# First keys, masks and values of two attentions are requested during the expert layer ahead of them

## What was changed

The raising of the counters moves. TensorE raises `_sc` and `_o` before the expert layer ahead, and VectorE raises `_scfree` there. SyncE's program is unchanged: it reaches the attention's loads once it has issued all chunk loads of the expert layer (and, in layer 2, the loads of the projection weights). It can then issue keys 0, mask 0, keys 1, mask 1 and values 0 at once; keys 2 wait for the scores of batch 0 as before.

```diff
@@ TensorE
             pe.wait_ge(sem("w_ready"), w_count("l1r"))
+            pe.sem_inc(sem("l2a_sc"), 2)
+            pe.sem_inc(sem("l2a_o"), 2)
             ffn(FFN1)
@@ TensorE, in single()
-                pe.sem_inc(sem(name + "_sc"), 2)
-                pe.sem_inc(sem(name + "_o"), 2)
                 scores(0, 0, 1)
@@ TensorE
             pe.wait_ge(sem("w_ready"), w_count("l2r"))
+            pe.sem_inc(sem("l3a_sc"), 2)
+            pe.sem_inc(sem("l3a_o"), 2)
             ffn(FFN2)
@@ VectorE
             router("l1r", FFN1)
+            dve.sem_inc(sem("l2a_scfree"), 2)
             ffn(FFN1)
@@ VectorE, in single()
-                dve.sem_inc(sem(name + "_scfree"), 2)
                 dve.sem_inc(sem(name + "_ofree"), 1)
@@ VectorE
             router("l2r", FFN2)
+            dve.sem_inc(sem("l3a_scfree"), 2)
             ffn(FFN2)
```

## What the kernel has to compute

```python
# layer 2
K = k_cache.at[:, past:].set(K_new); V = v_cache.at[:, past:].set(V_new)
scores = jnp.einsum('bqe,bke->bqk', Q, K) * scale + attention_mask
attn = jax.nn.softmax(scores, axis=-1)
out = jnp.einsum('bqk,bke->bqe', attn, V)
# layer 3
scores = jnp.einsum('bsd,bmd->bsm', hidden_states, memory_tokens) * scale
scores = jnp.where(memory_mask[:, None, :], scores, -1e30)
out = jnp.einsum('bsm,bmd->bsd', jax.nn.softmax(scores, axis=-1), memory_tokens)
```

## Baseline

| | |
|---|---|
| median of 3 executions | 1395.01 us (1393.45 to 1398.57) |
| the profiled execution | 1397.7 us |
| its span | 1396.0 us |
| TensorE busy | 1037.7 us (74%) |
| VectorE / ScalarE / GpSimd busy | 832.7 (60%) / 507.3 (36%) / 315.5 us (23%) |
| chain that ended last, by engine | PE 41%, DVE 16%, issue 6%, DMA 5% |
| of it, loads of values (`sb_arena<-in_ctxB`) | 4% |
| one load of keys / of values in layers 2 and 3 | 1444 KB / 1536 KB, median 10.9 / 12.8 us from issue to landing |

### One profiled run, no edit

The page is one execution under the profiler, slowest core; times in us unless marked ns, Lnnn a source line. Parts: engine busy times, 40 slices in busy tenths (PEclk is TensorE's granted clock), DMA queues, the critical chain, the costliest instruction groups (busy, mean ns, idle before and its releaser), DMA issues.

```text
span 1396.0 us, 24842 instructions
## 1 busy us (share of the span) xinstructions
PE 1037.7 (74%) x8868; PEld 836.1 (60%) x8868; DVE 832.7 (60%) x1435; ACT 507.3 (36%) x1138; POOL 315.5 (23%) x446
## 2 busy tenths in 40 slices
PE   0123259999698988787896796799629999859947
PEld 0122259999656666555665694455429999735536
DVE  6788825666676766566673454343475666657744
ACT  2133324444245555455564341122203444313212
POOL 2234522222132322232221330000203222100011
PEclk9856569999959989798998698999759999979968
DMA  9777469711026656656500020797001111068501
GB/s 326 224 200 211 96 163 177 159 56 56 12 77 143 131 114 145 137 108 131 111 3 25 23 71 0 246 315 275 31 0 46 56 56 56 23 250 299 199 8 31
DMA packets 45546, 167.32 MB, mean 120 GB/s; under 512 B 9832, under 2 KB 16360, under 8 KB 39320
## 3 DMA queue, kind: packets, MB, share of 16 engines
q1 hardware_dynamic: 45464, 166.16, 43.5%
HBM read 144.44 MB, written 21.71 MB: 119 GB/s over the span
## 4 chain that ended last, share of the span: by engine, by line
PE 41%; DVE 16%; issue 6%; DMA 5%; ACT 2%; POOL 1%; DVEq 1%; SPq 0%; ACTq 0%; PEldq 0%; POOLq 0%
PE ps L821 38%; DVE sb_mx L1442 5%; DMA sb_arena<-in_ctxB 4%; DVE sb_hlo L1361 3%; DVE sb_sg L1349 1%; PE ps L856 1%; ACT sb_sg L684 1%; DVE sb_stat L1175 1%; PE ps L1119 1%; POOL sb_rstd L496 1%; PE ps L951 1%; DVE sb_x L1385 0%; DMA sb_arena<-in_ctxT 0%; DVE sb_arena L1311 0%; PE ps L879 0%
## 5 line engine op out<-in xcount | busy, mean ns | idle before, releaser
L1442 DVE TENSOR_REDUCE sb_mx<-ps 100x1 f32<-100x482 f32 x384 | 225.4, 651 | 115.2 <-PE ps L821 112.8
L821 PE MATMUL ps<-sb_arena 128*100 128x256 f32 (+9 forms) x660 | 192.7, 447 | 112.5 <-DMA sb_simb<-in_sim 50.4
L821 PEld LDWEIGHTS ps<-sb_arena 128*100 128x100 f32 (+3 forms) x660 | 110.6, 177 | 190.1 <-issue 102.0
L510 POOL TENSOR_TENSOR sb_wlo<-sb_wraw,sb_whi 128x512 fp32r<-128x512 f32 (+1 forms) x122 | 125.2, 1028 | 351.4 <-ACT sb_whi L659 351.4
L821 PE MATMUL ps<-sb_arena,sb_tail 96*100 96x482 bf16 x384 | 145.8, 441 | 35.9 <-DVE sb_mx L1442 18.6
L821 PE MATMUL ps<-sb_xhi,sb_whi 128*128 128x400 f32 x472 | 166.9, 354 | 3.5 <-ACT sb_Wb L648 1.8
L821 PE MATMUL ps<-sb_xlo,sb_whi 128*128 128x400 f32 x472 | 165.8, 351 | 0.0
L821 PE MATMUL ps<-sb_xhi,sb_wlo 128*128 128x400 f32 x472 | 165.1, 350 | 0.0
L1349 DVE TENSOR_TENSOR sb_sg<-sb_sg,sb_Wb 128x400 f32<-128x400 f32 x108 | 63.0, 583 | 149.6 <-ACT sb_sg L684 149.6
L821 PE MATMUL ps<-sb_tail,sb_arena 97*128 97x100 bf16 (+3 forms) x2304 | 139.9, 233 | 11.1 <-issue 8.5
L821 PEld LDWEIGHTS ps<-sb_tail,sb_arena 97*128 97x128 bf16 (+3 forms) x2304 | 123.3, 107 | 27.8 <-issue 13.5
(11 more groups left out here) (192 smaller groups left out, 1704.9 us busy)
## 6 DMA issues: line engine op xcount, KB each, us to landing
sb_arena<-in_ctxB SPq DMA_DIRECT2D x16, 1536.0 KB, 12.8
sb_arena<-in_ctxT SPq DMA_DIRECT2D x16, 1444.0 KB, 10.9
sb_wraw<-in_l_w SPq DMA_DIRECT2D x49, 384.0 KB, 3.1
parts<-sb_arena SPq DMA_DIRECT2D x32, 541.5 KB, 6.2
sb_arena<-parts SPq DMA_DIRECT2D x32, 541.5 KB, 6.1
sb_arena<-in_ctxA SPq DMA_DIRECT2D x8, 1536.0 KB, 12.0
sb_arena<-in_ctxP SPq DMA_DIRECT2D x16, 722.0 KB, 10.6
sb_arena<-parts SPq DMA_DIRECT2D x32, 361.0 KB, 7.5
```

Of the source, the lines that this page charges most:

```text
L510: pool.tensor_tensor(wlo[k][:, a:z], wraw[k][:, a:z], whi[k][:, a:z], ALU.subtract)\
L821: return pe.matmul(o, l, r, start=start, stop=stop, **kw)
L1442: dve.tensor_reduce(mx[:, h % GRP, j:j + 1], ps[0:Q, j, 0:AW], AX.X, ALU.max).then_inc(sem("l1_amax"), 1)
```

## Timing with the edit

The kernel now needs 0.91% less time.

The changed kernel took 1382.62 us (median of 4 executions, 1379.53 to 1385.78) against 1395.95 us (1393.45 to 1398.57) of the kernel before on the same chip. The ratio is 0.9909, its 95% interval 0.9881 to 0.9938: faster by 0.9%, 13.3 us by the medians. That is the forecast direction, and outside the range of 1369 to 1381 us. In the later timings one execution of the kernel before, 1411.72 us at the lowest granted clock of its series (0.859), was in a slow state and is left out of all comparisons.

A forecast was written before the change was run, and what follows sets the result against it. Layer 2's attention was held bound by late first loads and a refill loop on saturated transfers, layer 3's start by its first keys. 14 us plus 6.27 us, summed as 20.5 us, gave 1374.5 us, between 1369 and 1381 us.

The forecast's parts named there:

- Layer 2 was forecast at 14 us: Attention of layer 2: first weighted sum 10 us sooner, plus another 4 us from the refill loop; 14 us.
- first weighted sum was forecast 10 us sooner: Layer 2: first scores start at 880.3 us, first weighted sum ends at about 898.5 instead of 908.74 us.
- 4 us from the refills: Layer 2 after the first sum: the loop runs at TensorE's pace, three waits of about 2 us go, less residue.
- the loop of value refills: Layer 2: a sum frees a value buffer, its 19.23 us refill holds the next sum; should fall to TensorE's pace.
- 5.7 MB less to move: Layer 2: 5.7 MB, 17.5 us, loaded early and unseen; the remaining 23.4 MB need 72 us, less than TensorE's eight turns.
- Layer 3 was forecast at 6.3 us: Attention of layer 3: loop already TensorE's; only the first keys, 6.27 us, are on the chain, and they go.
- masks, queries and clock: Said to set the remaining uncertainty of the 1374.5 us forecast; no size given for any of them.
- the way to no gain: Early transfers slow the last expert chunks' writes and conversions, later waits return: about 1396 us; within 0.5% 0.03, slower 0.01.

The follow-up runs named there:

- the eight traces: One trace each: kernel before twice, the change twice, layer 2 early only, layer 3 early only, values not early, only keys 0 and mask 0 early; spans 1375.5 to 1402.6 us.
- the first two traces: The first trace of the kernel before, span 1396.0 us, and the first trace of the changed kernel, span 1377.8 us.
- the second comparison: The changed kernel timed once more without further edit, against the kernel before: 1377.13 us, ratio 0.9866 (0.9834 to 0.9898).
- the second trace of the kernel before: The kernel before run again with no edit, on another chip, one execution: 1404.34 us beside one of 1402.7 us.

## Afterwards

### Why the prediction was right in its mechanism and wrong in its range

**The main cause of the gain.** The faster kernel has the first keys and masks of its two single-head attentions in place when they start, instead of requesting them then. From the last projected value to the last weighted sum the attention of layer 2 took 111.2 us before and 96.9 us after, 14.3 us less; over the eight traces of the two kernels and their variants it is 111.2, 111.7 and 114.0 us without early loads there and 96.9 to 97.1 us with the full set of early keys and masks. Layer 3, between the norms around its attention, went from 116.7 or 116.8 us to 111.2 to 112.5 us. Outside these two stages nothing moved with the change.

**Layer 2 was forecast at 14 us: right.** The 14.3 us are 6.5 us of waiting in front of the first scores (7.0 us for keys before, 0.5 us for the last projected value after), 4.0 us in five waits for values, 0.8 us in one for ScalarE, 2.5 us of clock, and 0.5 us in the groups behind the waits (10.63 us each on the chain, 10.54 us after). The clock was no term of the sum on its own account; it came in through the duration of a set of scores at the full clock. The first scores took 7.60 us before and 5.12 us after. TensorE's instructions of the kernel before, with the idle time before each in brackets:

```profile
886.82 7.60 PE L821 MATMUL ps<-sb_arena 128*100 128x512 f32 x16 [7.04 <-DMA sb_arena<-in_ctxT]
896.25 5.11 PE L821 MATMUL ps<-sb_arena 128*100 128x512 f32 x16 [1.83 <-DVE sb_arena L1485]
```

and windows of the kernel before, then of the one after (PEclk is the third number from the end):

```profile
886.00:890.00 4.00, 3.18 (x4) 1.28 (x5) 0.00 (x0) 0.00 (x0) 0.00 (x0) 0.50 1.03 257
890.00:894.00 4.00, 4.00 (x11) 1.68 (x10) 0.00 (x0) 0.00 (x0) 0.00 (x0) 0.77 1.02 392
```

```profile
882.00:886.00 4.00, 3.64 (x14) 1.75 (x12) 0.26 (x1) 0.00 (x0) 0.11 (x1) 1.00 0.01 4
886.00:890.00 4.00, 2.54 (x6) 1.09 (x7) 3.06 (x2) 0.87 (x1) 0.24 (x1) 1.00 0.71 247
```

After 7 us without work TensorE was granted half its clock (1.2 GHz) for the first scores; without the pause it kept 2.4 GHz. The Trainium skill, in "TensorE: Matmul & The Clock Gate", part 1 on the clock gate, says that an idle TensorE falls back to 1.2 GHz and returns to 2.4 GHz after sustained work; the windows agree.

Between the norms, which take in the projections ahead of the attention, the first two traces differ by 15.6 us (142.65 and 127.07 us). The 1.3 us more are not the change's: the 64 matmuls of the projections took 20.6 to 20.8 us in three traces and 19.4 to 19.7 us in the other five, and one of the five has no early loads ahead of this attention.

**The first weighted sum was forecast 10 us sooner: right.** It ended at 899.3 us (893.60 us and 5.7 us of a sum) against the 898.5 us forecast and 908.74 us before. From there to the last sum it was 82.7 us before and 78.0 us after, 4.7 us less, where the forecast had 4 us from the refills.

**That the loop of value refills would dissolve was right, the reason too broad.** The forecast held it to be a matter of 5.7 MB less to move. With keys 0 and mask 0 alone early, about 2 MB, no wait for values was left, and with the value load put back behind the start of the attention the kernel took 1377.13 us, just as with the full change, which took 1377.13 us on the same chip. What bound before was that keys 0, mask 0, keys 1 and mask 1 stood ahead of the first values, so the first sum and the refills behind it came late. The first values landed 19.7 us after their issue before, and TensorE started the first sum 0.2 us later; they landed 13.2 us after it with keys 0 and mask 0 out of the way, and 7.8 us with both sets out. A batch brings 1444 KB of keys, 1536 KB of values and 564 KB of mask, 11.2 us at the 325 GB/s of the full queue (DMA share 0.99) by our estimate, against TensorE's 11.57 us a batch. So the queue can keep up with TensorE, but gains little on it, and a late start is made up only over several batches.

**Layer 3 was forecast at 6.3 us: too much by 0.9 us in the first trace and by 2 us in three others.** That its later batches went at TensorE's pace already was right; no wait for values stood there before. The term was the whole transfer on the chain, 6.27 us. With the keys there, TensorE waited for the next thing, GpSimd's copy of the queries, which starts only once the transposed tokens are stored; the first scores started 1.07 us after the tokens were ready, so 5.4 us came in the first trace, 5.5 us with the value load put back, and 4.3 us in three others, where the first scores ran longer at the lower clock (7.57 to 7.75 us for 6.77).

**The step that failed is the one from the stages to the measured time.** The prediction took the sum of the stages for the gain of the medians, within 6 us. The stages of the two first traces give 14.3 + 5.4 = 19.7 us against a forecast of 20.5 us, yet the first comparison gave 13.3 us (ratio 0.9909, 0.9881 to 0.9938) and the same kernel again 18.7 us (ratio 0.9866, 0.9834 to 0.9898). Single executions of one kernel lie some 10 us apart: of the changed one 1375.09 to 1386.28 us. The two traces of the kernel before differ by 6.6 us in their span, 6.0 us of it in stages that the change doesn't touch and 5.5 us in the attention of layer 1 alone (385.9 and 391.4 us). That is the clock: for the same 5408 matmuls TensorE was busy 320.3 us at a mean granted clock of 0.863 in the one and 326.1 us at 0.853 in the other. The times of the executions go with it too. Of the six of the changed kernel in the second comparison four had a mean granted clock of 0.870 to 0.873 and took 1375.09 to 1377.47 us, and two had 0.862 and 0.863 and took 1386.28 and 1380.55 us; the four of the first comparison had 0.864 to 0.868. That these four drew no higher clock was chance, as far as is known. The range of 1369 to 1381 us was put down to masks, queries and clock, without a size for any of them, and left no room for this spread in medians of four executions. All ten executions of the changed kernel have their median at 1380.0 us, and the 22 of the kernel before in the same two comparisons at 1395.8 us: 15.8 us. The stages say about 20 us. Whether the 4 us between them are chance or a small cost that the eight traces don't show is open. The intervals allow a gain of 8.7 to 16.6 us in the first comparison and 14.2 to 23.2 us in the second, and only the second takes in the 20 us.

**That the early transfers slow the expert layer was named as the way to no gain: not so.** The early loads are issued in the last third of the expert layer ahead of layer 2's attention and in the last eighth of the one ahead of layer 3's. In the first, TensorE took 22.88 to 22.91 us from the 251st matmul behind the norm, about a us after the first of these issues, to the last one, in all eight traces, with and without the loads. In the second it took 24.72 to 24.74 us from the 841st matmul, again about a us behind the first issue, to the last one, in all eight. The last chunks show the same: from one low-half subtraction to the third behind it, it is 10.29 us in the first trace of the change (833.01 to 843.30 us) and in the kernel before (831.50 to 841.79 us), at a DMA share of 1.04 and of 0.01. These two layers do differ between traces as a whole, 87.0 to 88.4 us and 228.1 to 229.8 us between their norms. But the difference is there long before the first early issue, after 20 to 30 of their microseconds in the one layer and 50 to 60 in the other, and in the first layer a kernel without early loads there shows it too (88.2 us).

### What to carry to other kernels

A prologue load deserves a look at what gates it: here counters that say "two buffers are free" were raised at the start of the consumer, though the buffers were free 50 us before. Price the load by the wait that it ends, plus the slow start of TensorE behind that wait, less the next wait that was hidden under it; a few first requests are enough. Here keys 0 and mask 0 alone, which stand ahead of all others in the queue, gave 10.2 of the 14.3 us in the one trace of them. Before a range is given for a change of 1%, look at how far single executions of the kernel lie apart: here that spread, as far as the runs show, decided where the measured time fell, and not the mechanism.

### What the runs showed that was not expected

The lower clock strikes even without a long wait. With only the first keys early, TensorE idled 2.1 us before scores 1, after a sparse stretch, and was granted 0.57 from 890 to 894 us; in the last sum the grant was 0.61 from 976 to 980 us:

```profile
890.00:894.00 4.00, 4.00 (x6) 1.33 (x5) 2.27 (x3) 1.59 (x2) 0.00 (x0) 0.57 1.03 333
...
976.00:980.00 4.00, 4.00 (x12) 2.74 (x12) 0.00 (x0) 0.43 (x3) 0.00 (x0) 0.61 0.00 0
```

Each cost 1.7 us. In the trace of the full change the same last sum of layer 2 took 5.75 us, and in the second trace of the kernel before 6.85 us, so the same code meets either clock. The projections ahead of layer 2's attention vary too: their 64 matmuls took 20.62 to 20.82 us in three traces and 19.35 to 19.68 us in five, with and without early loads in both groups. The three traces are those in which the expert layer ahead was short (87.0 to 87.3 us, and 88.1 to 88.4 us in the five), so one stage took back most of what the other had given; such a pair of stages is to be read together. The Trainium skill, same page and part, says that the number of slow matmuls at the start of work varies from run to run; these differences of 1.1 to 1.7 us in one and the same group of matmuls agree with it, and with many such groups in a kernel they are a part of the spread between executions.
